# A two-layer attention and mixture-of-experts network on one core: the shared expert is started inside the last attention head, and the first two heads are reordered

## What was changed

1. **End of attention and shared stage.** The barrier between them is gone. The last head is written out. VectorE puts the first shared batch's moments and normalization between the last head's biases; TensorE turns it and routes it between the last head's weighings; the shared units of batch 0 follow at once. The last head's denominators, output scaling and output projection are spread over shared batches 0 and 1, in banks 6 and 7 (xs of batch 3 is what they add to, so only shared batch 3 needs them).
2. **Routing a batch ahead.** Batch b+1 is normalized, turned, routed, ranked and given its slots during the units of batch b. The normalized rows are written straight to the scatter's rows (`rows_d`), and the multiply and add that modulate them (`payload`) move from GpSimd to VectorE. The map of tiles moves from after unit 5 to after unit 1 of the last batch.
3. **Experts' weights** are loaded when the last output projection is done, with no barrier before.
4. **First two heads.** The maxima of head 1 start between the scores of head 0; the weighings are spread; the last layer-0 turn goes to banks 0 and 1; the load of the query and key weights of heads 2 and 3 is issued ahead of the store of the kept tiles; GpSimd takes both inverse roots before it starts its additions; 30 more filler matmuls (`keep_busy`) stand between.

```diff
 # SyncE
+                    sp.wait_ge(S["qk_mm"], 4)
+                    load_qk(2, 0)
+                    load_qk(3, 1)
                 sp.wait_ge(E["c_kept"], NHALF * (b + 1))
                 sp.dma_start(hkeep[b], kept[b]).then_inc(G["h_kept"], 16)
...
-            meet(8)
-
+            sp.wait_ge(S["wo_mm"], 2 * ALL_PAIRS + WO_AT)
             for e in range(E1):
                 sp.dma_start(wexp[:, e, :], a["wex"][e]).then_inc(G["we_in"], 16)
-            meet(12)
+            meet(8)
 # GpSimd
-            add_head(0, 0, False, range(1, 2))
             inverse_root(f"c0{B - 1}")
-            add_head(0, 0, False, range(2, 3))
             inverse_root(f"c1{B - 1}")
-            add_head(0, 0, False, range(3, T))
+            pool.wait_ge(S["ln_norm"], NORM_TAGS[f"c1{B - 1}"] * T + T)
+            add_head(0, 0, False)
...
-            scaled_out(1, HEADS - 1)
+            first_pairs(B - 1, True, PAIRS - 1)
             pool.sem_inc(S["wo_ok"], 1)
+            add_head(0, HEADS - 2)
+            add_head(1, HEADS - 1, True, range(1, 4))
+            inverse_root("d0")
+            add_head(1, HEADS - 1, True, range(4, T))
             pool.wait_ge(G["filled"], 16 * NFILL)
-            end_batch(pool, 0)
...
-            inverse_root("d0")
-            payload(0)
             for b in range(B):
+                pool.wait_ge(S["h_rows"], 2 * b + 2)
                 pool.wait_ge(S["slots"], b + 1)
...
-                if b + 1 < B:
-                    payload(b + 1)
+                    if b == 0 and t == TPH - 1:
+                        scaled_out(1, HEADS - 1)
+                        pool.sem_inc(S["wo_ok"], 1)
 # VectorE, first heads
             bias(0, 0, 3)
             c_first(B - 1)
+            max_half(1, 1, 0, 0)
             bias(0, 0, 4)
+            c_second(B - 1, (0,))
+            max_half(1, 1, 0, 1)
             bias(0, 0, 5)
-            c_second(B - 1)
+            c_second(B - 1, (1,))
+            max_half(1, 1, 1, 0)
             bias(0, 0, 6)
             c_third(B - 1)
+            max_half(1, 1, 1, 1)
             bias(0, 0, 7)
 # VectorE, last head and shared stage
+            bias(1, HEADS - 1, 2)
+            moments_of(0, 0)
+            bias(1, HEADS - 1, 3)
+            moments_of(0, 1)
+            bias(1, HEADS - 1, 4)
+            add_out(ALL_PAIRS - 2, 1)
+            bias(1, HEADS - 1, 5)
             norms_of(0)
+            bias(1, HEADS - 1, 6)
+            invert(0, HEADS - 2, 0)
+            bias(1, HEADS - 1, 7)
             turned_in(0)
+            for c in range(1, NINV):
+                invert(0, HEADS - 2, c)
+            payload(0)
+            route_logits(0)
+            route_probs(0)
+            route_hits(0)
             for b in range(B):
                 ahead = b + 1 < B
                 unit(b, 0)
+                if b == 0:
+                    route_slots(0)
+                else:
                     add_out_of(b - 1)
+                if ahead:
+                    moments_of(b + 1, 0)
                 unit(b, 1)
+                if ahead:
+                    moments_of(b + 1, 1)
+                else:
+                    tile_map()
                 unit(b, 2)
+                for i in range(NHALF):
+                    if b == 0:
+                        invert(1, HEADS - 1, i)
+                    elif b == 1:
+                        add_out(ALL_PAIRS - 1, i, 6 + i)
+                if ahead:
+                    norms_of(b + 1)
                 unit(b, 3)
                 if ahead:
+                    turned_in(b + 1)
+                if b == 0:
+                    for c in range(NHALF, NINV):
+                        invert(1, HEADS - 1, c)
                 unit(b, 4)
                 if ahead:
+                    payload(b + 1)
+                    route_logits(b + 1)
                 unit(b, 5)
                 if ahead:
+                    route_probs(b + 1)
                 unit(b, 6)
                 if ahead:
+                    route_hits(b + 1)
                 unit(b, 7)
+                if ahead:
+                    route_slots(b + 1)
 # TensorE, first heads
+            keep_busy(4, 5)
             pe.wait_ge(S["xb_done"], EACH["xb_done"] * B)
             scores(0, 0, 0)
+            keep_busy(4, 1)
...
+            scores(0, 0, 3)
+            max_half(1, 1, 0, 0)
             project_v(0, 0)
...
+            weigh(0, 0, 0, 6)
+            turn(f"c1{B - 1}", 0, xcs[B - 1])
+            project_qk(0, 2, 0)
+            weigh(0, 0, 0, 7)
+            for t in range(3, T):
                 for i in range(NHALF):
+                    keep_busy(2, 1)
                     max_half(1, 1, t, i)
 # TensorE, last head and shared stage
+            weigh(1, HEADS - 1, ALL_PAIRS - 1, 1)
             turn_in(0)
+            for j in range(2, 6):
+                weigh(1, HEADS - 1, ALL_PAIRS - 1, j)
+            route_in(0)
+            weigh(1, HEADS - 1, ALL_PAIRS - 1, 6)
+            weigh(1, HEADS - 1, ALL_PAIRS - 1, 7)
             for b in range(B):
-                route_in(b)
                 for u in range(UNITS):
                     unit(b, u)
+                    if u == 0 and b == 0:
+                        rank(0)
+                    elif u == 0:
                         turn_out(b - 1)
                     if u > 0:
                         down(b, u - 1)
+                    if u == 2 and b == 0:
+                        sum_head(1, HEADS - 1, 6)
+                    if u == 1 and b == 1:
+                        for i in range(NHALF):
+                            out_proj(ALL_PAIRS - 1, i, 6 + i)
+                    if u == 3 and ahead:
                         turn_in(b + 1)
+                    if u == 5 and ahead:
+                        route_in(b + 1)
+                    if u == UNITS - 1 and ahead:
+                        rank(b + 1)
```

More of the change, by code:

```diff
@@ L149 @@
 TURN_ORDER += [f"c1{B - 1}"]
+for order_ in (LN_ORDER, NORM_ORDER, TURN_ORDER, COPY_ORDER):
+    order_ += [f"d{b_}" for b_ in range(B)]
 LN_TAGS = {tag: i for i, tag in enumerate(LN_ORDER)}
@@ L153 @@
 COPY_TAGS = {tag: i for i, tag in enumerate(COPY_ORDER)}
-LN_TAGS.update({f"d{b}": b for b in range(B)})
+YD_AT = NHALF * B
 EACH = {"f_moments": 32, "f_eps": 8, "f_rstd": 8, "f_h": 24, "f_xn": 8, "rb_steps": 9 + 2 * T,
@@ L323, in network @@
         hTs = [hT[:, :], hTc]
+        rows_d = [hps[b % 2][:, :, 2:2 + D] for b in range(B)]
+        gus = [modb[:, 0:T, :].rearrange("p a b -> p (a b)")] + [spair[:, :]] * (B - 1)
         xcs = [xc] * (B - 1) + [tok_(big[:, 0, :])]
@@ L451, in _, with next_pair @@
             sp.wait_ge(G["h_kept"], 16 * B + 16)
[L453 to L461, removed]
+            def next_pair(p, g, new_batch=None, qk=True):
+                at = (lambda v: v) if isinstance(p, int) else sp.snap
+                vb = at(2 * p + 2)
+                ua, ub = at(2 * T * p + T + ST_AT), at(2 * T * p + 2 * T + ST_AT)
+                da, db = at(2 * T * p + T), at(2 * T * p + 2 * T)
+                if qk:
+                    sp.wait_ge(S["qk_mm"], at(4 * p + 4))
+                    sp.sem_inc(G["passed"], 1)
+                    load_qk(g, 0)
+                    load_qk(g + 1, 1)
                 sp.wait_ge(S["v_mm"], vb)
@@ L480, in next_pair @@
                 load_near(g + 1, 1)
-            with sp.Fori(0, B) as b:
+            next_pair(0, 2, qk=False)
+            with sp.Fori(1, PAIRS - 1) as q:
+                next_pair(q, 2 * q + 2)
+            next_pair(PAIRS - 1, 0, 0)
+            with sp.Fori(1, B - 1) as b:
                 with sp.Fori(0, PAIRS - 1) as q:
@@ L560, in scale, with inverse_root @@
                 pool.tensor_tensor(out, w, over(modg[:, b, m, :], list(w.shape)), ALU.mult).then_inc(S[sem], 1)
-            def inverse_root(tag):
+            def inverse_root(tag, halves=range(NHALF)):
                 s = tag[0] == "c"
-                for i in range(NHALF):
+                for i in halves:
                     ts = slice(i * TPH, (i + 1) * TPH)
@@ L628, in first_pairs @@
                 add_head(1, 2 * first + 3)
-                with pool.Fori(2, PAIRS) as q:
+                with pool.Fori(2, pairs) as q:
                     pool.sem_inc(S["wo_ok"], 1)
@@ L634, in _ @@
             first_pairs(0, False)
-            with pool.Fori(1, B) as b:
+            with pool.Fori(1, B - 1) as b:
                 first_pairs(b, True)
-            scaled_out(1, HEADS - 1)
+            first_pairs(B - 1, True, PAIRS - 1)
             pool.sem_inc(S["wo_ok"], 1)
+            add_head(0, HEADS - 2)
+            add_head(1, HEADS - 1, True, range(1, 4))
+            inverse_root("d0")
+            add_head(1, HEADS - 1, True, range(4, T))
             pool.wait_ge(G["filled"], 16 * NFILL)
-            end_batch(pool, 0)
             def scattered(b):
                 pool.wait_ge(G[f"scattered{b % 2}"], 16 * K1N * T * (b // 2 + 1))
[L646 to L654, removed]
             def scatter(b, t):
```

(125 more changed lines are left out.)

95 lines of the change are left out of this document (42 added, 53 removed).

## What the kernel has to compute

```python
# per layer: mod = silu(c) @ wmod, six vectors (shift, scale, gate, twice)
h = layernorm(x) * (1 + ca) + sa
x = x + ga * attention(h)          # layer 0: linear attention + MLP; layer 1: below
h = layernorm(x) * (1 + cb) + sb
x = x + gb * moe(h)

def L1_attention(x):               # 4 batches x 1024 tokens x 128, 16 heads of 64
    xn = layer_norm(x, gamma, beta)
    att = q @ k.T / 8 + alibi_bias # per head 1024 x 1024
    return softmax(att) @ v @ Wo

def L1_moe(x):                     # 8 routed experts, top 2, and a shared expert
    probs = softmax(x @ gate_W.T)
    gates = probs where it is one of the two largest, else 0
    routed = sum_e gates[:, e] * (silu(x @ w1[e]) * (x @ w3[e])) @ w2[e]
    shared = (silu(x @ w1_s) * (x @ w3_s)) @ w2_s / 8
    return 0.5 * shared + 0.5 * routed
```

## Where the time went without the edit

| | |
|---|---|
| time, median of 3 | 2434.63 us (2431.76 to 2435.26) |
| the profiled execution | 2437.33 us, span 2435.5 us, mean granted clock 0.967 |
| busy over the span | TensorE 94%, VectorE 72%, GpSimd 57%, ScalarE 53% |
| 440 to 480 us (first head, hand-written) | TensorE 28.53 of 40 us, VectorE 24.08, granted clock 0.67 |
| 1000 to 1500 us (steady attention) | TensorE 500.00 of 500 us, VectorE 392.77, granted clock 1.00 |
| 2020 to 2080 us (end of attention, start of shared stage) | TensorE 50.02 of 60 us, VectorE 36.55, granted clock 0.81 |
| 2080 to 2140 us (shared stage) | TensorE 52.39 of 60 us, VectorE 45.85, granted clock 0.99 |
| 2140 to 2200 us (last scatter, barrier, first expert tiles) | TensorE 42.90 of 60 us, VectorE 20.04, granted clock 0.78 |
| chain of waits, by engine | TensorE 85%, VectorE 6%, issue 3% |

### One profiled run, no edit

One profiled execution on the slowest core, in us unless ns is written; L12 is line 12 of the kernel. 1 busy time (PEld: TensorE's weight loads), 2 busy tenths in 40 slices (PEclk: granted clock), 3 DMA queues, 4 the chain that ended last, 5 costly groups with the idle time before them and its releaser, 6 DMA issues.

```text
span 2435.5 us, 39831 instructions
## 1 busy us (share of the span) xinstructions
PE 2288.8 (94%) x10704; PEld 1353.4 (56%) x10705; DVE 1747.0 (72%) x4461; ACT 1284.6 (53%) x1712; POOL 1385.0 (57%) x751
## 2 busy tenths in 40 slices
PE   4999999799999999999999999999999997969995
PEld 2566565356565555555555555555555554436663
DVE  5687886687778777877777777777777765744444
ACT  0323323366666666666666666666666662324442
POOL 2122120477677777777777767677767684743221
PEclk7999999799999999999999999999999997979998
DMA  7002202000000000000000000000000003111114
GB/s 280 1 1 80 80 1 98 16 16 11 13 10 15 19 14 10 13 12 14 18 12 13 13 11 12 13 22 11 11 14 11 13 22 117 38 38 45 42 41 128
DMA packets 71375, 81.94 MB, mean 34 GB/s; under 512 B 18340, under 2 KB 56996, under 8 KB 71144
## 3 DMA queue, kind: packets, MB, share of 16 engines
q1 hardware_dynamic: 66952, 72.11, 9.4%
q0 software_dynamic: 4352, 8.99, 1.1%
HBM read 50.49 MB, written 32.66 MB: 34 GB/s over the span
## 4 chain that ended last, share of the span: by engine, by line
PE 85%; DVE 6%; issue 3%; DMA 1%; POOL 1%; ACT 1%; SPq 1%; POOLq 0%; DVEq 0%; ACTq 0%
PE P L1775 18%; PE P L1739 12%; PE P L1760 9%; PE P L1761 9%; PE P L1705 4%; PE P L2109 3%; PE P L1885 3%; PE P L2113 3%; PE P L2132 3%; PE P L1782 3%; PE P L1793 2%; PE P L1871 2%; PE P L1690 2%; PE P L1744 1%; PE P L1933 1%
## 5 line engine op out<-in xcount | busy, mean ns | idle before, releaser
L1424 ACT ACTIVATE big<-P 128x1024 f32<-128x1024 f32 x512 | 511.9, 1020 | 198.6 <-PE P L1761 85.6
L941 DVE CUSTOM_DVE_ANT_0 big<-P,near 128x512 f32<-128x512 f32 x512 | 348.8, 681 | 234.2 <-PE P L1739 232.3
L1775 PE MATMUL P<-big,V 128*64 128x512 f32 x2048 | 483.0, 603 | 0.0
L586 POOL TENSOR_TENSOR spair<-spair,big 128x1024 f32<-128x1024 f32 x192 | 457.0, 2380 | 13.2
L586 POOL TENSOR_TENSOR opair<-opair,big 128x1024 f32<-128x1024 f32 x192 | 456.4, 2377 | 13.1
L1739 PE MATMUL P<-Ka,Qa 96*128 96x512 f32 x1008 | 444.0, 463 | 7.5 <-DVE mhalf L941 2.4
L1760 PE MATMUL P<-Qa,Ka 97*128 97x512 f32 x1024 | 409.2, 400 | 3.6 <-ACT big L1424 2.1
L944 DVE TENSOR_REDUCE mhalf<-P 128x1 f32<-128x512 f32 x512 | 349.1, 682 | 85.7 <-PE P L1739 74.9
L1761 PE MATMUL P<-Qb,Kb 128*128 128x512 f32 x1024 | 407.2, 398 | 0.0
L1739 PEld LDWEIGHTS P<-Ka,Qa 96*128 96x128 f32 x1008 | 182.5, 191 | 224.1 <-issue 117.4
L573 POOL TENSOR_TENSOR big<-big,sinv 128x512 f32<-128x512 f32 x64 | 81.6, 1275 | 377.1 <-DVE sinv L915 377.1
(11 more groups left out here) (299 smaller groups left out, 3489.9 us busy)
## 6 DMA issues: line engine op xcount, KB each, us to landing
slots<-later SPq DMA_DIRECT2D x4, 4224.0 KB, 14.6
Ka<-auxrows SPq DMA_DIRECT2D x66, 128.0 KB, 2.2
big<-in_wex SPq DMA_DIRECT2D x8, 768.0 KB, 9.8
xt<-slots SPq DMA_DIRECT2D x76, 66.0 KB, 1.8
wqk<-in_whead SPq DMA_DIRECT2D x66, 64.0 KB, 1.8
near<-in_aux SPq DMA_DIRECT2D x66, 64.0 KB, 1.8
big<-yrows SPq DMA_DIRECT2D x8, 512.0 KB, 7.2
hT<-hkeep SPq DMA_DIRECT2D x5, 512.0 KB, 3.5
```

What stands on the lines that cost most here:

```text
L586: pool.tensor_tensor(psum8[s][:, :], psum8[s][:, :], pfull[:, j % RING, :], ALU.add).then_inc(S["p_added"], 1)
L941: dve.tensor_tensor_reduce(waste, P[:, bank, :], near[s][:, left:left + HALF], -1.0, 3.0e38, ALU.add, ALU.min, mhalf[:, i, t:t + 1]).then_ ...
L1424: act.activation(pfull[:, j, :], banks(2 * (j % 2)), ACT.Exp, scale=DH1 ** -0.5).then_inc(S["exp_done"], 1)
L1775: mm = pe.matmul(P[64 * i:64 * i + 64, 4, :], V1[:, j, s, :], half(pfull[:, j, :], i), start=(j == 0), stop=(j == T - 1))
```

## Measured

Run time went down by 1.6%.

| | before | after |
|---|---|---|
| time, median | 2434.95 us (2431.76 to 2436.65, 4 runs) | 2394.46 us (2393.89 to 2396.32, 4 runs) |
| ratio, 95% interval | | 0.9836 [0.9825, 0.9848] |
| span of the profiled execution | 2435.5 us | 2394.5 us |
| mean granted clock | 0.967 | 0.980 |

The change is 40.5 us faster by the medians; 2394 us had been forecast. The gains add up to the 41.0 us between the two spans.

A forecast was written before the change was run, and what follows sets the result against it. The prediction held that TensorE fills the untouched steady attention loop and engines wait for each other at its edges. It summed 33 us at the far edge and 8 at the first heads to 41, from 2434.6 to 2394 us, range 2378 to 2410.

The forecast's parts named there:

- the other edge: From the steady attention loop's end through the shared stage: 33 us gained, 25 before the first shared unit and 8 after.
- At the first heads both waits go, VectorE's work stays: First two heads: VectorE's waits of 3.4 and 4.6 us vanish, with little else, 8 us gained.
- behind the weights' load: First heads: VectorE waited 4.6 us for TensorE, itself held by the weights' load; this wait was to go.
- About 25 us from the last weighing to the first unit: Attention's end: first shared unit follows the last weighing, winning about 25 of the 27.4 us between them.
- the 2 that the forecast had allowed: Last head: first batch's normalization waits for GpSimd's root behind three additions, delaying the last two biases, 2 us.
- The last scatter lies under the last batch's units: Shared stage's end: last scatter, a batch ahead, hidden under units; then a turn, an addition and one barrier.
- VectorE then sets the pace: Shared stage: VectorE, taking GpSimd's multiply and add, becomes the limit; 125 us to first expert matmul, was 132.8.
- 33, 28, 27, 27 and 10 us: Shared stage: times of the four batches, then from last unit to first expert matmul; 125 us in all.
- The other side's figure: Shared stage: VectorE delays every unit, TensorE's clock falls, batches take 45 us, fillers lengthen first heads; about 2445 us; slower: 0.03.
- a term too large by 5.5 us: Attention's end: the gain of about 25 us between the last weighing and the first shared unit.
- one too small by 3: Shared stage: first unit to first expert matmul takes 125 us instead of 132.8, 8 us gained.

## Afterwards

### Why the total was right and most of its parts were not

**The time was right, in part by luck.** Forecast 2394 us with 8 us at the first heads and 33 at the other edge; measured 2394.5 us with 8.5 us in the first two heads, 30.8 from the last denominators of the steady loop to the first expert tile, and 1.8 us in the stretches before, between and after these. 1.5 of these 1.8 us lie ahead of the first mark, which stood anywhere from 417.8 to 423.0 us in kernels that are alike up to it: they are chance. The steady attention loop stayed at 1493.1 us, as forecast.

**The main cause of the gain.** 30.8 of the 41.0 us between the two traces arose between the last heads and the expert tiles, mainly from two things. (1) The last head's denominators, inversions, scaling and output projection no longer stand alone ahead of the shared stage: with them and the first batch's normalization put back in a row there, still with no barrier, this stretch took 170.8 us against 159.0, so the overlap is worth 11.8 us. (2) The multiply and add of the scattered rows left GpSimd: with them put back alone, it took 173.7 us, 14.8 us more. Between those two runs and the kernel before, 4.2 us of the 30.8 are left for everything else, if the two add up, which no run shows; about 2.3 us of it stood where the barrier was. Routing a batch ahead was not taken back alone, so what it is worth by itself is open.

**"At the first heads both waits go, VectorE's work stays": the size was right, the step was wrong.** The forecast took 8 us there from two waits of VectorE for head 1's maxima, 3.4 and 4.6 us. In place of those it now waits 10.9 us at one place; over the first two heads its idle time fell from 19.6 to 17.5 us only, while its busy time fell from 45.0 to 38.7. What went was work time: 16 normalizations of 128 columns took 4.2 and 6.2 us beside GpSimd's additions, and 2.1 and 2.1 us once GpSimd took both inverse roots first and held its additions until the normalizations had ended, 6.1 us less. With GpSimd's old order alone put back, the second eight took 10.3 us and the first two heads 12.8 us more. The fillers count too: without them the granted clock in 440 to 480 us was 0.70 instead of 0.91, and the first two heads took 3.3 us more. The single effects need not add up to the 8.5 us. That their sum came out at the forecast's 8 is luck.

**The weights' load was only one of two things that the projection waited for.** The forecast took TensorE's wait "behind the weights' load" to go when the load was issued ahead of the store of the kept tiles. But SyncE still gives leave for the projection only after that store and a wait for it. From the store's issue to the projection it was 5.9 us before (452.3 to 458.2) and 3.7 after (447.1 to 450.8). With the leave, too, moved ahead of the store, the first two heads took 50.2 us instead of 56.2. A load that is early doesn't help an operation that also waits for a second semaphore from the same queue.

**"About 25 us from the last weighing to the first unit": the step is right, one term in it is mis-sized.** The unit does follow at once. But the last head became 7.9 us longer, not 2. VectorE's timeline after the change shows the first batch's normalizations, between the last head's biases, and GpSimd's beside them; the first line is the same group before the change:

```profile
2031.14 2.35 DVE L715 TENSOR_SCALAR xn<-xs,mv,rstd 128x128 f32<-128x128 f32 x8
```
```profile
1995.04 6.23 DVE L721 TENSOR_SCALAR hp<-xs,mv,rstd 128x128 f32<-128x128 f32 x8 [2.48 <-POOL rstd L581]
```
```profile
1995.95 4.97 POOL L600 TENSOR_TENSOR spair<-spair,big 128x1024 f32<-128x1024 f32 x2
```

These eight took 2.35 us before the change, when GpSimd ran only their inverse roots, and 6.23 us now, until GpSimd's second addition had ended. The last two biases, exponentials and weighings stand behind them. The wait for the root took 2.5 us, near the 2 that the forecast had allowed for it; the 6.2 us of the normalizations behind it were not in the sum. With this work moved behind the last head, the head was 7.2 us shorter. So of the 27.4 us that had lain between the last weighing and the first unit, 27.4 less 7.9, or 19.5 us, were gained, and not 25. It is the same effect as in the first heads.

**"The last scatter lies under the last batch's units": true of the scatter, not of its end.** TensorE's last units now end at 2119.3 us, as the last of the 16 scatters is issued (2118.0), so the scatter does lie under them; from the end of the units to the first expert matmul it is 11.2 us, forecast 10. But the stage still ends with the scatter: its landing and GpSimd's drain (5.3 us) last until 2125.6 us, VectorE's last addition only until 2122.8. From the last batch's first scatter to the first expert matmul it is 33.1 us, as before (32.4), since sixteen scatters at one per 1.26 us take 20 us and the drain stands behind them. What became shorter is the way to it: 88.5 us from the first unit to the last batch's first scatter, 100.3 before.

**"VectorE then sets the pace": wrong for the inner batches.** The stage's time was put nearly right: 33, 28, 27, 27 and 10 us forecast, 33.4, 27.0, 25.2, 24.7 and 11.2 measured, 121.6 us from the first unit to the first expert matmul where 125 had been forecast and 132.8 stood before. But it is TensorE that fills the inner batches: they follow each other by 26.0, 27.0 and 25.3 us (their first scatters), TensorE was busy for all of each, VectorE for 22.2, 21.5 and 20.4. Before, GpSimd and VectorE paced the stage together: the multiply and add of the scattered rows took 4.4 us on GpSimd, during which two VectorE operations of 0.2 us took 3.0 and 1.6 us, 2.3 us until the slots came, then 16 scatters of 1.26 us and 2.1 us of roots: 29.1 us in all. With the multiply and add back on GpSimd it was 31. Their move was booked in the forecast as a load on VectorE, and the relief of GpSimd was not a term.

**The other side's figure.** The forecast's strongest case against itself, four batches of 45 us and about 2445 us in all, doesn't add up: 180 us and 10 behind them are 57 more than 132.8, which with the 25 us won is some 2467 us before anything from the first heads. None of it came: the longest batch took 33.4 us, and the clock was at full speed in the inner ones.

**Short operations of VectorE wait for long ones of GpSimd.** One normalization of 128 columns took 0.33 us alone and up to 2.4 us beside additions, which take 2.4 us each, and a group of them ends within 0.4 us of GpSimd's last addition (451.1 and 451.0 us with the old order of the roots, 2001.3 and 2000.9 us after the change). VectorE's maxima, one of whose inputs is PSUM, kept their 0.69 us beside additions throughout the steady loop. The Trainium skill, "SBUF — State Buffer", section "SBUF: two separate sides", says that VectorE and GpSimd share a pair of ports under an exclusive lock, held for a whole instruction, so that the other blocks and doesn't merely slow down, for VectorE operations in a two-port mode or, against a GpSimd operation that reads SBUF, with two SBUF inputs. These rows agree; which of the two conditions the normalizations meet, no run here shows.

### What to carry to other kernels

Price an operation moved onto or off GpSimd by what VectorE does beside it, not by its own length: a group of eight normalizations took 2.1, 4.2, 6.2 or 10.3 us beside none, one, two or four GpSimd additions of 1024 columns. When a load is moved ahead, list every semaphore that its consumer waits for, since the wait stays with the last of them. And check a forecast by stretches between marks that both traces have: here a right total was made of a term too large by 5.5 us, one too small by 3 and two wrong mechanisms, one for the first heads and one for the shared stage.

### What the runs showed of the hardware beyond the forecast

- A VectorE operation on 64 float32 columns (0.22 us alone) lasted 2.2 to 3.0 us while a 1024-column GpSimd operation ran.
- The reverse, weaker: single indirect DMA issues of GpSimd took 1.65 and 1.68 us instead of 0.96 at 2101 to 2105 us, where VectorE ran its 768-column operations of the tile map.
- GpSimd's drain after the last scatter had landed took 5.31 us in all eight traces.
- The end of layer 0 moved between 417.8 and 423.0 us from trace to trace, up to 0.2% of the time, as much as the smaller effects here; the steady loop varied by 0.3 us in 1493.
